# Issuing x of slot 0 behind four chunks of the first adapter instead of six

### Which function is being tuned?

```python
# x: (128, 64, 1024) f32; cond_w: (16, 64, 64); adapter_w: (8, 1024, 1024)
W = cond_w[cond_ids]                          # one 64x64 matrix per sample, ids 0..15
x = x + einsum('bct,bcd->bdt', x, W)
w = adapter_w[adapter_ids]                    # one 1024x1024 adapter per sample, ids 3..7
x = x + einsum('bsi,boi->bso', x, w)
```

### What was edited?

SyncE issues four chunks, then the two halves of x, then the other four chunks. It no longer waits for the whole table; DVE makes a separate two-number tile as soon as the two sample columns are there, with its own semaphore.

```diff
+        first_samples_i = sb("first_samples_i", [1, 2], I32)
+        samples_made = sem("samples_made")
@@ SyncE
-            for c in range(6):
+            for c in range(4):
                 load_first(c)
-            sp.wait_ge(table_made, 1)
+            sp.wait_ge(samples_made, 1)
             _, first_samples = nc.values_load_multi_w_load_instructions(
-                table_i[0:1, SAMPLE_A:SAMPLE_B + 1], engines=[sp.engine], min_val=0, max_val=B - 1,
+                first_samples_i[:], engines=[sp.engine], min_val=0, max_val=B - 1,
                 skip_runtime_bounds_check_because="the table is made on the chip, of clipped indices")
             for k, sample in enumerate(first_samples):
                 sp.dma_start(x_in[0][k * C:(k + 1) * C, :], x_rows[bass.ds(sample * C, C), :]).then_inc(x0_loaded, 16)
-            for c in range(6, CHUNKS_PER_GROUP):
+            for c in range(4, CHUNKS_PER_GROUP):
                 load_first(c)
@@ DVE
-            nc.vector.tensor_copy(table[:, SAMPLE_A:SAMPLE_A + 1], got[:, 0, 0:1])
+            link(nc.vector.tensor_copy(table[:, SAMPLE_A:SAMPLE_A + 1], got[:, 0, 0:1]))
+            nc.vector.tensor_copy(first_samples_i[:], table[0:1, SAMPLE_A:SAMPLE_B + 1]).then_inc(samples_made, 1)
```

### What did one profiled run look like?

How to read it: one execution, slowest core, us unless ns; L and a number is a source line. 1 busy time by engine, 2 the same in 40 slices (tenths; PEclk the granted TensorE clock), 3 DMA queues, 4 the chain that set the end, 5 groups by cost and what they waited for, 6 DMA issues and landing times.

```text
span 827.1 us, 17869 instructions
## 1 busy us (share of the span) xinstructions
PE 808.9 (98%) x3580; PEld 669.5 (81%) x3581; DVE 448.7 (54%) x472; ACT 279.2 (34%) x515; POOL 23.4 (3%) x60
## 2 busy tenths in 40 slices
PE   4999999999999999999999999999999999999998
PEld 4888888788888888888888888888888888888886
DVE  6666666566765434666663466665443343343342
ACT  3323424333333323424333233333332332332232
POOL 1100000010000000000000000000000000000000
PEclk9999999999999999999999999999999999999999
DMA  6344343444433324444333444433332233232232
GB/s 212 105 119 151 121 140 96 126 128 139 138 104 88 98 79 121 124 146 122 109 101 83 119 122 145 129 106 95 93 101 61 89 94 83 77 101 78 75 101 76
DMA packets 73952, 90.88 MB, mean 110 GB/s; under 512 B 13780, under 2 KB 64468, under 8 KB 73940
## 3 DMA queue, kind: packets, MB, share of 16 engines
q1 hardware_dynamic: 63616, 57.45, 23.2%
q10 hardware_dynamic: 10324, 33.30, 15.2%
HBM read 57.15 MB, written 33.55 MB: 110 GB/s over the span
## 4 chain that ended last, share of the span: by engine, by line
PE 82%; DVE 5%; issue 2%; ACT 2%; DVEq 2%; ACTq 1%; SPq 1%; DMA 1%; POOL 0%; POOLq 0%
PE z_ps L467 12%; PE first_ps L467 12%; PE z_ps L468 12%; PE first_ps L468 12%; PE z_ps L470 12%; PE first_ps L470 11%; PE y_ps L481 3%; PE y_ps L482 3%; PE y_ps L483 3%; DVE w_turned L779 2%; DVE x_turned L794 2%; DVEq L206 1%; ACT xt_hi L572 1%; ACT w_hi L568 1%; DMA w_nat<-in_L_cond_weight_dram 1%
## 5 line engine op out<-in xcount | busy, mean ns | idle before, releaser
L467 PE MATMUL z_ps<-w_hi,xt_hi 128*128 (+1 forms) x528 | 205.6, 389 | 0.5 <-DVE xt_lo L803 0.5
L468 PE MATMUL z_ps<-w_lo,xt_hi 128*128 (+1 forms) x528 | 205.4, 389 | 0.0
L467 PE MATMUL first_ps<-w_hi,xt_hi 128*128 x528 | 205.4, 389 | 0.0
L468 PE MATMUL first_ps<-w_lo,xt_hi 128*128 x528 | 205.4, 389 | 0.0
L470 PE MATMUL z_ps<-w_hi,xt_lo 128*128 (+1 forms) x512 | 199.2, 389 | 0.0
L470 PE MATMUL first_ps<-w_hi,xt_lo 128*128 x480 | 186.7, 389 | 0.0
L794 DVE STREAM_TRANSPOSE x_turned<-x_in 128x1024 f32<-128x1024 f32 x66 | 141.5, 2144 | 26.2 <-issue 23.3
L572 ACT ACTIVATE xt_hi<-x_turned 128x1024 fp32r<-128x1024 f32 x66 | 70.0, 1061 | 234.1 <-DVE x_turned L794 229.1
L803 DVE TENSOR_TENSOR xt_lo<-x_turned,xt_hi 128x1024 fp32r<-128x1024 f32 x61 | 74.8, 1225 | 78.4 <-ACT xt_hi L572 78.4
L467 PEld LDWEIGHTS z_ps<-w_hi,xt_hi 128*128 128x128 f32 x528 | 99.1, 188 | 21.7 <-issue 0.9
L467 PEld LDWEIGHTS first_ps<-w_hi,xt_hi 128*128 128x128 f32 x528 | 99.1, 188 | 20.7
(11 more groups left out here) (137 smaller groups left out, 418.0 us busy)
## 6 DMA issues: line engine op xcount, KB each, us to landing
x_in<-in_x_dram SPq DMA_DIRECT2D x536, 64.0 KB, 2.0
out_dram<-y ACTq DMA_DIRECT2D x126, 256.0 KB, 3.1
w_nat<-in_L_cond_weight_dram SPq DMA_DIRECT2D x128, 128.0 KB
w_nat<-in_L_cond_weight_dram SPq DMA_DIRECT2D x4, 512.0 KB, 5.5
w_turned<-in_L_cond_weight_dram SPq DMA_DIRECT2D x2, 512.0 KB, 5.9
y<-in_L_cond_weight_dram SPq DMA_DIRECT2D x2, 512.0 KB, 8.1
x_turned<-in_L_cond_weights_dram SPq DMA_DIRECT2D x2, 256.0 KB, 4.0
x_in<-in_x_dram SPq DMA_DIRECT2D x2, 256.0 KB, 6.3
```

The costliest lines, as they stand in the source:

```text
L467: nc.tensor.matmul(to, xt_hi[h][:, t, :], whi, start=(t == 0), stop=False)
L468: mm = nc.tensor.matmul(to, xt_hi[h][:, t, :], wlo, start=False, stop=last and not pair)
```

### How long did it take before?

| what | value |
|---|---|
| time, median of 3 runs | 830.72 us (828.99 to 831.37) |
| the profiled execution: own time | 828.85 us |
| its span | 827.1 us |
| PE busy | 808.9 us (98% of the span) |
| DVE busy | 448.7 us (54%) |
| ACT busy | 279.2 us (34%) |
| PE waited for x of slot 0 | 3.4 us, once |
| PE waited for anything else after that | 0.5 us, once |
| chunk 7 turned: 8 PE instructions from 27.29 us | 1.06 us |
| DMA busy share, 12 to 14, 14 to 16, 16 to 18 us | 0.95, 0.99, 1.02 |

### Faster or slower?

New time over old: 0.9974, so close to no change.

The changed kernel takes 829.24 us (median of 20 runs, 827.45 to 830.99), the kernel before 831.21 us (20 runs, 828.99 to 834.05). The ratio is 0.9974, with a 95% interval of 0.9965 to 0.9982: about 2.2 us faster, between 1.5 and 2.9 us.

The account below looks back on a forecast made before the run. The start was taken as bounded by full DMA engines, with chunk 7 as new floor; 28.1 - 26.9 = 1.2 us gained, set against the clock risk, made 1.0 us likeliest: 829.7 us, range 828.2 to 831.2 us.

Parts of the forecast that it names:

- what the start gains reaches the end: From the first main matmul on, PE waits only once more, for 0.5 us, so the start's gain or loss should reach the end.
- x goes out 1.2 us earlier and, more important, two chunks less stand before it: At the start's loads: sample numbers ready at about 12.8 us, not 14.0 us, and 1 MB less queued ahead of x.
- x lands near 18.5 us and the wait of 3.43 us vanishes: At PE's wait for x: x should land just as PE ends the turns of chunk 3, removing the 3.43 us.
- chunk 7 is the new floor: Before the main matmuls: chunk 7 at 25.28 us, 0.46 us add, 1.06 us turns and a little hand-over, about 26.9 us.
- The sum: Start of the main matmuls: 28.10 us before, about 26.9 us with the change, so 1.2 us gained.
- the half clock may eat the gain in the new order: At PE's gaps before chunks 4 to 7: clock stays 0.50 through first main matmuls, costing some 1.5 us more than gained, 832.2 us.

### Why was the prediction right in its direction and too small in its size?

The forecast was 829.7 us, about 1.0 us faster, within 828.2 to 831.2 us. Measured were 829.24 us and a gain of 2.2 us (1.5 to 2.9), over twice the one forecast; the time fell inside the range because the range is 3 us wide.

The main cause of the gain is the place of x in the queue of loads. Behind six chunks x came last of what TensorE could use, and TensorE, which turns in a fixed order, stood at x for 3.4 to 4.8 us in three traces of that order. Chunks 4 and 5 were there before x: with POOL free to add to them at once, it did so at 20.3 and 22.2 us, and x came at 24.5 us. TensorE then had five turns to work off, the first ones at half clock, and its main matmuls began 2.8 to 4.1 us behind the add to the last chunk. Behind four chunks there is no backlog and they begin 1.4 us behind that add, in all four traces. Moving x in the order alone gave a ratio of 0.9965 to the kernel before, about 2.9 us; leaving the loads as they were, letting TensorE turn x behind chunk 5 and taking the table's move out of POOL's way gave 0.9973, so it is the mismatch of the two orders that costs, not the landing of the chunks.

Point by point:

- That what the start gains reaches the end: right. From the first main matmul to the end all traces have 798.3 to 800.1 us. About half of that spread are stands of TensorE between 100 and 200 us, 0 to 1.0 us in all, which come with either order.
- That x goes out 1.2 us earlier and, more important, two chunks less stand before it: the second half is the cause, and the first is worth nothing here: with the early samples alone the kernel took the time of the old order (ratio 1.0011 against 1.0014, both with one more register operation in each look at the table), and x, issued 1.3 us earlier, came 0.4 us earlier. The Trainium skill says, in "DMA: Bandwidth & Descriptors", section "Queues, rings and completion order", that SyncE has one ring on each of the same DMA engines and that each engine consumes its descriptors in ring order. The traces agree as far as they go: with PE waiting for it, x came at 22.4 to 24.2 us behind six chunks and at 19.6 to 21.5 us behind four, whether it was issued at 13.5 or at 14.8 us.
- That x lands near 18.5 us and the wait of 3.43 us vanishes: missed in size; TensorE turned x at 19.6 to 21.5 us in the four traces of the new order, and still stood 0.9 to 1.4 us for it in three of them.
- That chunk 7 is the new floor: right as a mechanism: 1.42 to 1.43 us from the start of its add to the main matmuls in all four traces of the new order, where the forecast counted 1.6 us.
- The sum, that chunk 7 still lands at 25.3 us and the main matmuls began at 28.1 us, so that 28.1 - 26.9 = 1.2 us are gained: this is the step that failed. Both ends were read from one execution, which was faster than all 20 timed runs of that kernel. Its add to chunk 7 was the earliest of ten traces (25.28 us, against 25.9 to 27.5 us), and its backlog (2.8 us behind the add, against 4.0 and 4.1 us) the smallest of the three traces of that order. With its span less that start (799.0 us) and 1.75 us between a run's time and its span, the median of before gives an estimated start of 831.21 - 1.75 - 799.0 = 30.5 us, and that of after 829.24 - 1.75 - 799.0 = 28.5 us. The term is about 2 us by this estimate, not 1.2 us.
- That the half clock may eat the gain in the new order: it was put on the wrong side. In the new order the turns have slack: with a granted clock of 0.50 from 22 to 24 us, and with 1.00 all along, the main matmuls started 1.43 us behind the add alike, and they ran at 1.00 in every trace of the new order. In the old order the half clock sat in the backlog. With 36 turns of the identity ahead of the wait for x, which kept the clock at 1.00, the old order gained about 1.8 us (0.5 to 3.2 us; ratio 0.9992 against 1.0014, both with the register operation), where moving x gave 4.1 us against the same kernel. Against the kernel before itself, 0.9992 (0.9979 to 1.0004) is not clear of the noise. The prediction had the row with 0.50 in hand and did not price what it already cost: three turns at 1.7 us and two at 0.8 to 1.0 us in a trace of the old order, against 0.9 to 1.0 us each with the clock kept.

The Trainium skill puts the last point so, in "TensorE: Matmul & The Clock Gate", section "What's actually happening": the half rate is the resting state and activity lifts it. The traces agree: 0.50 after a stand of 3.4 us or more, 1.00 throughout when the 36 turns of the identity filled most of it.

What stays open: two kernels with the old loads, the one with the 36 turns of the identity and the one with x turned behind chunk 5 and POOL's wait moved, start their main matmuls alike in their one trace each (28.69 and 28.73 us), yet were timed at 0.9992 and 0.9973, with intervals that hardly overlap (0.9979 to 1.0004, 0.9963 to 0.9983). Some of this is TensorE's later stands, 0.9 us in the one trace and none in the other; the rest, if it is real, is not shown. Open too is why the one register operation more seemed to cost 1.2 us in the old order and nothing with the whole change (0.9967 with it, 0.9974 without); the comparisons against a kernel that carries it are that much less sure.

### What carries over to other kernels?

Where an engine takes its inputs in a fixed order, issue the loads in that order: an input that lands late holds up others that are already there, and here the backlog was then worked off in part at the slow clock. An earlier issue was worth nothing measurable here with six chunks ahead of it; look for what stands before a load. And when a start differs between runs by more than a change is worth, compare the profiled execution's own time with the median before sizing a term from it.

### What did the runs show of the hardware?

- There is a stretch in which the DMA engines are as busy as ever but carry half as much, and it comes earlier when x is queued earlier. Windows of before (PE, PEld, DVE, ACT, POOL, granted clock, DMA share, GB/s):

```profile
16.00:18.00 2.00, 2.00 (x11) 2.00 (x10) 1.62 (x3) 1.73 (x4) 0.46 (x1) 1.00 1.02 404
18.00:20.00 2.00, 0.93 (x7) 0.73 (x5) 1.80 (x4) 1.39 (x3) 0.00 (x0) 1.00 1.07 211
```

  With the whole change the slow stretch (173 and 197 GB/s at shares of 0.95 and 1.12) lies from 16 to 20 us, and 410 GB/s follow from 22 to 24 us. So a busy share near 1 is not the full rate. Each half of x goes to 64 partitions, each chunk to 128. The Trainium skill's page "SBUF — State Buffer", section "Door 1: The DMA port swizzle", says that partitions 0 to 63 reach only 8 of 16 ports, and 64 to 127 the other 8; for 8 ports it gives about 218 GB/s at most. The measured 173 to 211 GB/s lie below that, but no run here varied the partitions, and x does not explain the whole stretch: at 211 and 264 GB/s the four us from 18 to 22 us carry about 0.95 MB before, and x has 0.5 MB. A shorter slow stretch comes before x is even issued at 14.8 us: 160 GB/s at a share of 1.06 from 12 to 13 us in the kernel that turns x behind chunk 5. The cause is not shown.
- The move of the table, 2.2 KB on ScalarE's queue, issued at 14.1 to 14.5 us in every trace, let POOL go on only at 20.4 to 22.8 us with x behind six chunks, and at 17.1 to 21.7 us with x behind four. So this small transfer took up to 8 us beside megabytes on another queue, and it gated the adds to chunks 4 and 5 wherever these stood behind it.
- The granted clock can fall after short stands too. With the whole change it fell to 0.50 from 22 us on in one trace, after stands of 0.7 and 1.4 us; in another, after stands of 0.5 and 1.3 us, it stayed at 1.00. With the loads as before, x turned behind chunk 5 and POOL's wait moved, it fell to 0.50 after stands of 2.3 and 0.8 us.
